# A decoder layer for 16 sequences: decay sums taken into the cross attention, the second feed-forward products and the last layer norm spread over two staging steps

## The chip, the cores and the metric

The kernel runs on one NeuronCore of a Trainium2 chip. TensorE (PE) multiplies matrices into eight banks of PSUM; VectorE (DVE), ScalarE (ACT) and GpSimd (POOL) work on tiles in SBUF, the first two on PSUM too; SyncE (SP) issues the DMAs. Every engine runs its own instructions in order and waits on semaphores for the others. The metric is the device time of one launch, in microseconds (us), median of the runs; less is better.

## What is computed

Sixteen sequences of 256 tokens with 256 features go through a gated delta-rule attention with three key and value pairs to a token, a cross attention over 77 context rows whose temperature comes from a small network on the statistics of its scores, and a feed-forward part; a layer norm follows each.

```python
# gated delta rule, 8 heads, 3 key/value pairs to a token
q = l2norm(short_conv(x @ Wq)) * d ** -0.5
k = l2norm(short_conv(x @ Wk)); v = short_conv(x @ Wv)      # silu inside short_conv
beta = 2.0 * sigmoid(x @ Wb)
g = -exp(A_log) * softplus(x @ Wa + dt_bias)
for each token:
    S = S * exp(g)
    for i in range(3):
        S = S + beta_i * k_i (v_i - k_i S)
    o = q S
o = rms_norm(o) * rms_weight * silu(x @ Wg)
x = layernorm(x + o @ Wo)
# cross attention: temperature t = exp(clip(net(mean, max, variance of the scores)))
x = layernorm(x + softmax(Q K^T / (2 t)) V @ Wo + bo)
# feed-forward
h = x @ W1 + b1
h = h + phase * w_imag * sin(theta + 0.1 * h) * 0.1
x = layernorm(x + relu(h) @ W2 + b2)
```

## The kernel before

Everything is float32 but some 32 by 32 blocks in float16. The sequences (batches `b`) follow one another. The recurrence of a batch is done in 8 chunks of 32 tokens (96 key rows). A software pipeline `chunks(b, steps)` takes its steps `c` from -3 to 7: step `c` holds the state work of chunk `c`, the inverse of chunk `c+1` ("back"), the powers of chunk `c+2` ("front") and the staging of chunk `c+3` ("stage"). So step -3 holds only the staging of chunk 0, and step -2 the staging of chunk 1 and the powers of chunk 0.

Between the steps of two batches stands `between(b)`: it interleaves the tail of batch `b` (output projection, cross attention, feed-forward) with the projections of batch `b+1`, `part(b + 1, 0)` to `part(b + 1, 6)`, 16 matmuls of 256 columns each (32 in the trace, where each float32 one counts twice) with a four-tap convolution. The eighth projection, the gate (`EARLY`, number 7), is done in quarters inside step -2. All orders are written out by hand, engine by engine, each engine having its own copy of the same program; POOL, ACT, PE and DVE each have their `chunks` and `between`. Three batches stand in a loop body (`UNROLL`), which begins behind step -3 of its first batch.

What stands around the change, in the order of PE: the scores, the temperature network `tail_net` (L1217 to L1222), part 3, the transposes of the weights `tail_weights` (L1233), parts 4 to 6 with the values and their output, the transposes of x2 (`tail_x2`, L1257), the first feed-forward products `tail_ffn` (L1268), the decay sums `decays` (L887 to L896), then step -3, which takes in the four quarters of the second feed-forward products `tail_ffn_out` (L1278, handed in as `mid`), then step -2 with the gate quarters (L871). The decay sums are seven matmuls that have 32 rows of weights each and fill bank 3, whose exponentials ACT takes (`e_in`, `e_out`), and four more of 512 columns into banks 5, 4, 6 and 7 (`SEG_BANKS`), whose exponentials are `e_seg` (L533). On ACT the sines of the feed-forward part precede these exponentials; on DVE `activate` (L1687, L1689) makes a quarter of the feed-forward activations, `fraction` (L1697, L1699) the fractions that the sines need, `roots_in` (L1432 to L1439) the scales of the keys, `n_and_weights` (L1483) half of a chunk's matrix X each time, and `tail_last` the last layer norm (L1613 to L1625), whose root POOL takes (`norm_root`, L439). On POOL `squares` (L344) feeds the norm products of PE (`norms_k`, `norms_q`, L932 and L938), `decays` (L355, L359) masks the exponentials for X, and `one_plus` (L365) prepares the second power. `dots` (L950) are the key products, in two groups that share bank 2; `powers` (L984) are chains of small products, with a copy on ACT (L587), a transpose (L1490) and a sum (L1498) on DVE between two of them. `first_turned` (L576), `blocks` (L568) and `stage_v` (L559) of ACT stand between X and the first power.

## Time and profile before

| | |
|---|---|
| median of 3 runs | 4650.26 us (4649.38 to 4656.36) |
| the profiled execution | 4652.36 us, span 4650.6 us |
| busy: PE, DVE, ACT, POOL | 4120.3, 3302.3, 2858.1, 2071.9 us |
| share of the span: PE, DVE, ACT, POOL | 89%, 71%, 61%, 45% |
| the chain that ended last | PE 70%, issue 10%, ACT 8%, DVE 7%, POOL 3% |
| mean granted clock of TensorE | 0.901 |

"Busy" is time in which an instruction ran on the engine. The chain is followed back from the last instruction, at each step to what released it. The granted clock is 1.0 at 2.4 GHz and 0.5 at 1.2 GHz; no other level stands in this trace. "Idle before <-releaser" is the idle time of an engine ahead of a group of instructions and what ended it.

### The profile page before, as it was taken

The numbers are of one execution on the slowest core, as the hardware profiler recorded it, in microseconds if no ns is written. First come the engines' busy times: TensorE is split into PE (matmuls) and PEld (weight loads), VectorE is DVE, ScalarE is ACT, GpSimd is POOL, SyncE is SP. The second block draws the span as 40 slices with busy tenths as digits, with TensorE's granted clock in tenths as the row PEclk, the third lists the DMA queues.
The fourth block names the chain that finished last, engine by engine and source line by source line (L and its number), as shares of the span: only waits on it lengthen the run. The fifth ranks groups of instructions, "written<-read, shape, count | busy, mean of one in ns | idle before, by whom it ended". The sixth has DMA issues, their size and how long they took to land.

```text
span 4650.6 us, 168739 instructions
## 1 busy us (share of the span) xinstructions
PE 4120.3 (89%) x67680; PEld 3541.6 (76%) x67680; DVE 3302.3 (71%) x9272; ACT 2858.1 (61%) x7669; POOL 2071.9 (45%) x2135
## 2 busy tenths in 40 slices
PE   6988989889898898988889888898988989889896
PEld 5877868777787777877778677786877868778685
DVE  5777767767678676777766767678676777766774
ACT  5665656656566565666655666566665666656664
POOL 3635435354353534535344363453634436354360
PEclk9898989989898898988989888898898989989897
DMA  3021110201102011020110201102011020110200
GB/s 121 4 67 34 34 68 13 67 26 42 60 13 76 17 42 60 16 73 17 50 52 15 75 15 50 52 15 75 15 50 52 16 86 4 59 42 24 69 5 20
DMA packets 42274, 196.60 MB, mean 42 GB/s; under 512 B 5744, under 2 KB 20352, under 8 KB 20864
## 3 DMA queue, kind: packets, MB, share of 16 engines
q1 hardware_dynamic: 41472, 185.50, 11.9%
q8 instruction: 552, 9.04, 0.8%
q14 instruction: 250, 2.05, 0.1%
HBM read 181.29 MB, written 4.19 MB: 40 GB/s over the span
## 4 chain that ended last, share of the span: by engine, by line
PE 70%; issue 10%; ACT 8%; DVE 7%; POOL 3%; DMA 1%; SPq 0%; POOLq 0%; DVEq 0%; ACTq 0%
PE bank L871 14%; PE bank L1043 6%; PE bank L950 5%; PE bank L1051 5%; PE bank L1090 5%; PE bank L984 5%; PE bank L1072 3%; PE bank L1268 3%; PE bank L1082 2%; PE bank L902 2%; ACT state_all L520 2%; DVE co L1406 2%; PE bank L1063 2%; PE bank L1023 2%; PE bank L932 2%
## 5 line engine op out<-in xcount | busy, mean ns | idle before, releaser
L871 PE MATMUL bank<-xT,w_part 128*128 128x256 f32 x4096 | 1037.9, 413 | 7.4 <-issue 2.5
L871 PEld LDWEIGHTS bank<-xT,w_part 128*128 128x128 f32 x4096 | 836.4, 208 | 154.2 <-DVE co L1406 15.2
L1406 DVE SCALAR_TENSOR_TENSOR co<-bank,conv_w,co 128x253 f32<-128x253 f32 (+2 forms) x2016 | 795.9, 470 | 42.9 <-ACT co L508 42.9
L508 ACT ACTIVATE co<-bank,conv_w 128x256 f32<-128x256 f32 x896 | 364.9, 482 | 252.2 <-PE bank L871 251.8
L332 POOL TENSOR_TENSOR state_all<-state_all 128x512 f32<-128x512 f32 x112 | 142.0, 1268 | 754.0 <-ACT state_all L520 754.0
L984 PE MATMUL bank<-desk 32*32 32x64 f16 (+1 forms) x15360 | 269.7, 188 | 158.5 <-ACT desk L576 102.7
L1490 DVE STREAM_TRANSPOSE desk<-desk 96x256 f16<-96x256 f16 x512 | 223.3, 436 | 228.8 <-ACT desk L587 221.6
L984 PEld LDWEIGHTS bank<-desk 32*32 32x32 f16 x15360 | 194.6, 94 | 242.2 <-issue 209.7
L587 ACT ACTIVATE desk<-bank 96x256 f16<-96x256 f32 x512 | 192.7, 376 | 300.0 <-PE bank L984 296.7
L400 POOL TENSOR_TENSOR r_and_v<-space,c_ones 32x256 f32<-32x256 f32 x384 | 276.8, 721 | 102.4 <-PE bank L1043 74.3
L370 POOL TENSOR_TENSOR space<-c_eye_b,space 96x256 f32<-96x256 f32 x128 | 93.0, 726 | 514.6 <-DVE space L1498 514.6
L599 ACT ACTIVATE r_and_v<-bank,vnorm 96x128 f32<-96x128 f32 x1024 | 287.6, 375 | 2.4 <-PE bank L1072 0.2
L1043 PE MATMUL bank<-state_all,r_and_v 128*128 128x128 f32 x2048 | 282.9, 282 | 5.3 <-DVE state_all L1461 5.2
L1461 DVE SCALAR_TENSOR_TENSOR state_all<-bank,e_in,r_and_v 128x128 f32<-128x128 f32 x1024 | 280.9, 335 | 7.6 <-PE bank L1090 6.5
L344 POOL TENSOR_TENSOR space<-space 128x1024 f32<-128x1024 f32 x96 | 186.3, 1940 | 224.2 <-ACT space L540 130.1
L412 POOL TENSOR_TENSOR rstd<-rs_in,minus_half 128x2 f32<-128x2 f32 x128 | 89.6, 700 | 423.6 <-DVE rs_in L1529 423.6
L1483 DVE SCALAR_TENSOR_TENSOR x_both<-bank,bneg,space 96x128 f32<-96x128 f32 x768 | 214.3, 338 | 75.2 <-PE bank L950 74.0
L1470 DVE SCALAR_TENSOR_TENSOR state_all<-state_all,e_in,bank 128x128 f32<-128x128 f32 x896 | 245.1, 332 | 20.5 <-PE bank L1051 20.5
L1043 PEld LDWEIGHTS bank<-state_all,r_and_v 128*128 128x128 f32 x2048 | 248.3, 191 | 13.6 <-DVE state_all L1461 8.3
L1051 PE MATMUL bank<-state_all 96*128 96x128 f32 x1792 | 256.0, 286 | 2.9 <-issue 2.8
L520 ACT ACTIVATE state_all<-bank,conv_w 128x253 f32<-128x253 f32 (+2 forms) x672 | 257.5, 507 | 0.0
L1505 DVE TENSOR_TENSOR state_all<-bank,kend 96x512 f32<-96x512 f32 x256 | 174.0, 680 | 115.2 <-PE bank L1051 89.3
(248 smaller groups left out, 10228.6 us busy)
## 6 DMA issues: line engine op xcount, KB each, us to landing
w_part<-in_w_parts SPq DMA_DIRECT2D x160, 1024.0 KB, 4.9
state_all<-in_x SPq DMA_DIRECT2D x16, 256.0 KB, 2.8
x_tok<-in_x SPq DMA_DIRECT2D x16, 256.0 KB, 2.7
out_x<-x SPq DMA_DIRECT2D x16, 256.0 KB, 2.2
ctx_sb<-in_ctx SPq DMA_DIRECT2D x16, 77.0 KB
w_o<-in_w_o SPq DMA_DIRECT2D x1, 1024.0 KB, 5.0
xwq<-in_xwq SPq DMA_DIRECT2D x1, 512.0 KB, 6.3
xwk<-in_xwk SPq DMA_DIRECT2D x1, 512.0 KB, 6.1
```

Of the source, the lines that this page charges most:

```text
L400: pool.tensor_tensor(R[r, :, BLK * k:BLK * k + BLK], rd32[r], ones[r, 0:BLK].unsqueeze(1).to_broadcast([BLK, H, BLK]), ALU.mult).then_inc( ...
L508: ins = A(co[:, i, :], src[:, j, :], ACT.Copy, scale=conv_w[:, i, CONV - 1:CONV])
L520: ins = A(tap[k][:, j, late_by:], src[:, j, 0:T - late_by], ACT.Copy, scale=conv_w[:, i, k:k + 1])
L599: ins = A(Vn[0:L, h, :], bank[6 + g][0:L, P * j:P * j + P], ACT.Copy, scale=vnorm[n % SLOTS][:, h:h + 1])
L871: ins = MM(bank[GATE_BANKS[q] if n == EARLY else 4 + q][:, T * j:T * j + T], w_part[e][:, k, o:o + DH], xT[:, k, :], start=(k == 0), stop= ...
L950: ins = MM(bank[2][0:L, P * j:P * j + P], kq[:, h, 0:L], kq[:, h, :], start=True, stop=True)
L984: ins = MM(bank[0][r, 2 * BLK * h + lo:2 * BLK * h + hi], Mp[cur][r, h], NR[cur][r, h, lo:hi], start=True, stop=True)
L1043: ins = MM(bank[6 + g][:, P * j:P * j + P], R[:, h, :], Wn[:, h, :], start=True, stop=True)
L1051: ins = MM(bank[6 + g][:, P * j:P * j + P], Ks[:, h, :], Y[0:L, h, :], start=True, stop=True)
L1406: v.scalar_tensor_tensor(o, src[:, j, 0:T - late_by], conv_w[:, tile, k:k + 1], o, ALU.mult, ALU.add).then_inc(s["tap_v"], 1)
L1461: ins = v.scalar_tensor_tensor(Wn[:, h, :], bank[6 + g][:, P * j:P * j + P], e_in[:, 0, c * H + h:c * H + h + 1], Vn[:, h, :], ALU.mult, A ...
L1470: ins = v.scalar_tensor_tensor(S[:, h, :], S[:, h, :], e_in[:, 1, c * H + h:c * H + h + 1], bank[6 + g][:, P * j:P * j + P], ALU.mult, ALU ...
```

## The change

Five things are moved; no arithmetic is changed.

- The decay sums of batch `b+1` go from behind the first feed-forward products to between `tail_net` and part 3, on PE and on ACT. They use banks 0 to 3 in place of 5, 4, 6 and 7. `tail_weights` of PE waits for their exponentials (`eseg_a`). The second half of the transposed weights `exT` goes to `x_both`.
- The second feed-forward products use banks 7 and 6 (`X3_BANKS`) in place of 1 and 0. Their first quarter stands behind the norm products of step -3, two behind the second dot group, the last behind the first power of step -2. The first feed-forward products take banks 2, 3, 0, 1.
- The gate quarters of step -2 move one power later each.
- On DVE the activations of the last two quarters stand inside step -3, and the last layer norm is cut into three pieces in step -2; `finish` (two fills of the state and a copy) goes behind step -3, and `tail_norm` into part 6. On POOL its root stands between `squares` and `decays` of chunk 1, and `one_plus` of chunk 0 moves into step -3.
- ACT copies the x2 transposes ahead of the tap products of part 6 (`late`), stages the values and half of chunk 1's keys in step -3. The loop now begins behind step -2.

PE between the temperature network (L1222, in the new numbers L1236) and part 3 (L871, L879). Before:

```order
L1220 MATMUL bank<-h,tw 128x16
L1222 MATMUL bank<-h,tw 128x16
L862 REGISTER_ALU
L845 ISA
L871 MATMUL bank<-xT,w_part 128x256 x4
```

After:

```order
L1234 MATMUL bank<-h,tw 128x16
L1236 MATMUL bank<-h,tw 128x16
...
L895 MATMUL bank<-gdec,c_upto 128x64
L896 MATMUL bank<-gdec,c_ones 128x64
L897 MATMUL bank<-gdec,c_after 96x64
L899 MATMUL bank<-beta,c_spread 96x64 x3
L906 MATMUL bank<-r_and_v,c_after 96x512 x4
L869 REGISTER_ALU
L852 ISA
L879 MATMUL bank<-xT,w_part 128x256 x4
```

The decay sums now stand ahead of part 3.

PE from the first feed-forward products (L1268, L1284) to the second dot group of step -3 and the first power of step -2 (L984, L994). Before:

```order
L1268 MATMUL bank<-space,w_part 128x256 x16
...
L891 MATMUL bank<-beta,c_spread 96x64 x3
L845 ISA
L896 MATMUL bank<-r_and_v,c_after 96x512
...
L1278 MATMUL bank<-w_part,desk 128x256 x4
L944 ISA
L950 MATMUL bank<-space 96x128 x4
L1275 REGISTER_ALU
```

After:

```order
L1284 MATMUL bank<-space,w_part 128x256 x16
L1183 ISA
...
L948 MATMUL bank<-c_ones,space 32x1 x8
...
L1297 MATMUL bank<-w_part,desk 128x256 x4
L957 ISA
L960 MATMUL bank<-space 96x128 x4
...
L994 MATMUL bank<-desk 32x32 x24
L1294 REGISTER_ALU
L1297 MATMUL bank<-w_part,desk 128x256 x4
L985 REGISTER_ALU
L994 MATMUL bank<-desk 32x64 x24
```

Dots and norm products follow the first feed-forward products directly, and quarters of the second products (L1297) stand between the staging work.

POOL in steps -3 and -2: squares of chunk 1 (L344, L345), root of the last layer norm (`rs_y`), masked decays of chunk 1 (L355, L356). Before:

```order
L359 TENSOR_TENSOR space<-desk,c_causal 96x8x32
L438 REGISTER_ALU
L439 TENSOR_TENSOR rs_y<-lnr,minus_half 128x2
...
L344 TENSOR_TENSOR space<-space 128x1024
L349 REGISTER_ALU
L355 TENSOR_TENSOR space<-desk,c_strict 96x8x96
```

After:

```order
L345 TENSOR_TENSOR space<-space 128x1024
L441 REGISTER_ALU
L442 TENSOR_TENSOR rs_y<-lnr,minus_half 128x2
L350 REGISTER_ALU
L356 TENSOR_TENSOR space<-desk,c_strict 96x8x96
L360 TENSOR_TENSOR space<-desk,c_causal 96x8x32
```

The root, and its wait for DVE's statistics, now stands ahead of the masked decays of chunk 1. The diff, cut to its core:

```diff
-        exT = desk[0:SK, 5120:5120 + ROWS * P].rearrange("p (r q) -> p r q", q=P)
+        exT = [u.rearrange("p (r q) -> p r q", q=P) for u in (desk[0:SK, 5120:5120 + XH * P], x_both[0:SK, 0:XH * P])]
...
-        FFN_BANKS = (3, 0, 1, 2)
-        FIRST_STEP, LATER_STEPS = (-SLOTS,), range(1 - SLOTS, CH)
+        FFN_BANKS = (2, 3, 0, 1)
+        FIRST_STEPS, LATER_STEPS = (-SLOTS, 1 - SLOTS), range(2 - SLOTS, CH)
         GATE_BANKS = (4, 3, 6, 7)
...
         EARLY = PARTS - 1
         FIRST, ROUND = 16 * (PARTS // 2), 16 * (STREAM // 2)
 
...
                         one_plus(m)
                     if stage:
                         squares(q)
+                        if c == 1 - SLOTS and mid:
+                            mid()
                         decays(q)
                     if back:
...
-                        if c == -SLOTS and mid:
-                            mid()
...
+                        if c == -SLOTS:
+                            one_plus(q)
                         key_roots(q)
...
+                if late and n == EARLY - 1:
+                    late()
...
-                if late:
+                if late and n < EARLY - 1:
                     late()
...
-                        if c == 1 - SLOTS:
-                            gate_out(b, 0)
...
                     if front:
                         power(1)
                         if c == 1 - SLOTS:
-                            gate_out(b, 1)
+                            gate_out(b, 0)
...
+                        if c == -SLOTS:
+                            act.wait_ge(s["conv_v"], (PARTS - 1) * b + PARTS)
+                            act.wait_ge(s["add_p"], ADDS * (PARTS - 1) * (b + 1))
+                            stage_v(0)
                         blocks(q)
+                        if c == -SLOTS:
+                            stage_kq(b, 1, (0, 1))
...
                         first_turned(q)
+                    if c == 1 - SLOTS:
+                        gate_out(b, 3)
...
                 for c in steps:
-                    if c == 1 - SLOTS:
-                        act.wait_ge(s["conv_v"], (PARTS - 1) * b + PARTS)
-                        act.wait_ge(s["add_p"], ADDS * (PARTS - 1) * (b + 1))
-                        stage_v(0)
                     step(c)
...
                 part(b + 1, 2, late=lambda: tail_net(b))
+                decays(b + 1)
                 tail_weights(b)
                 part(b + 1, 3)
...
                 tail_ffn(b)
-                decays(b + 1)
                 act.wait_ge(s["x2b_p"], 2 * b + 2)
-                chunks(b + 1, FIRST_STEP)
+                chunks(b + 1, FIRST_STEPS)
...
-                    if n == EARLY:
-
-                        pe.wait_ge(s["eseg_a"], 4 * b + 4)
-                        pe.wait_ge(s["gsum_a"], 2 * b + 2)
+                    if n == EARLY and not first(b):
+
+                        pe.wait_ge(s["hid_a"], 4 * b)
+                        if q >= 2:
+                            pe.wait_ge(s["yln_v"], 3 * TT * b)
...
-                pe.wait_ge(s["raw_a"], PARTS * BANKS * b + EARLY * BANKS)
...
-                    pe.wait_ge(s["hid_a"], 4 * b - 2)
+                    pe.wait_ge(s["qk_a"], 8 * b)
+                    pe.wait_ge(s["lt_v"], 2 * b - 1)
...
-                    conv_done((PARTS - 1) * b + EARLY - 1, SEG_BANKS[q] - 4)
+                    if SEG_BANKS[q] == 3:
+                        pe.wait_ge(s["gsum_a"], 2 * b + 2)
+                        pe.wait_ge(s["beta_s_a"], b + 1)
                     MM(bank[SEG_BANKS[q]][0:L, :], cst["after"][:], gtab[:, 16 * q:16 * q + 16, :], start=True, stop=True).then_inc(s["eseg_ps"], 1)
...
                     if front:
                         powers(0)
-                        if c == 1 - SLOTS:
-                            part(b, EARLY, banks=(0,))
+                        if c == 1 - SLOTS and mid:
+                            mid(3)
...
                     if stage:
-                        if c == -SLOTS and mid:
-                            mid(0, 1)
                         dots(q, 0)
-                        if c == -SLOTS and mid:
-                            mid(2)
                     if back:
                         across()
                     if stage:
                         if c == -SLOTS:
-                            pe.wait_ge(s["eseg_a"], 4 * b + 1)
+                            conv_done((PARTS - 1) * b + EARLY - 1, 1)
                         norms_k(q)
                         norms_q(q)
+                        if c == -SLOTS and mid:
+                            mid(0)
...
+                        if c == -1:
+                            pe.wait_ge(s["raw_a"], PARTS * BANKS * b + PARTS * BANKS)
                         values(0)
...
                     if stage:
+                        dots(q, 1)
                         if c == -SLOTS and mid:
-                            mid(3)
-                        dots(q, 1)
+                            mid(1, 2)
...
                     if front:
                         powers(4)
+                        if c == 1 - SLOTS:
+                            part(b, EARLY, banks=(3,))
...
                     if c == -SLOTS:
                         if mid:
-                            pe.wait_ge(s["hid_a"], 4 * b)
+                            pe.wait_ge(s["hid_a"], 4 * b - 3)
+                    if c == 1 - SLOTS and mid:
+                        pe.wait_ge(s["hid_a"], 4 * b)
                     if c == -1:
-                        pe.wait_ge(s["raw_a"], PARTS * BANKS * b + PARTS * BANKS)
+                        pe.wait_ge(s["raw_a"], PARTS * BANKS * b + EARLY * BANKS + 2)
                         pe.wait_ge(s["wt_p"], b + 1)
...
+            def tail_weights(b, more):
+
+                if more:
+                    pe.wait_ge(s["eseg_a"], 4 * b + 8)
...
             def tail_ffn_out(b, more, quarters):
                 pe.wait_ge(s["w_in0"], weights(b, PARTS + 1) if more else FIRST + ROUND * b + 16)
-                pe.wait_ge(s["hid_a"], 4 * b + 4)
+                if more:
+                    conv_done((PARTS - 1) * (b + 1) + EARLY - 1, 2)
+                    conv_done((PARTS - 1) * (b + 1) + EARLY - 1, 3)
+                    pe.wait_ge(s["raw_a"], PARTS * BANKS * (b + 1) + EARLY * BANKS)
                 for q in quarters:
                     pe.wait_ge(s["act_v"], 4 * b + q + 1)
                     for t in range(TT):
                         for f in (2 * q, 2 * q + 1):
-                            ins = MM(bank[(1, 0)[t]][:, 0:D], hid[:, f, P * t:P * t + P], fw2[:, f, :], start=(f == 0), stop=(f == FT - 1))
+                            ins = MM(bank[X3_BANKS[t]][:, 0:D], hid[:, f, P * t:P * t + P], fw2[:, f, :], start=(f == 0), stop=(f == FT - 1))
...
                 tail_ffn(b, more)
-                decays(b + 1)
-                chunks(b + 1, FIRST_STEP, lambda *quarters: tail_ffn_out(b, more, quarters))
+                chunks(b + 1, FIRST_STEPS, lambda *quarters: tail_ffn_out(b, more, quarters))
...
                         sums(1)
+                        if c == 1 - SLOTS and mid:
+                            mid[2]()
                     if state and not last:
                         new_state(0)
                     if stage:
                         roots_in(q)
+                    if c == 1 - SLOTS and mid:
+                        mid[3]()
...
                         n_and_weights(0)
+                        if c == -SLOTS and mid:
+                            mid[0]()
...
                         sums(3)
+                    if c == 1 - SLOTS and mid:
+                        mid[4]()
                     if stage:
                         n_and_weights(1)
+                        if c == -SLOTS and mid:
+                            mid[1]()
...
                     if stage:
-                        if c == -SLOTS and mid:
-                            mid()
                         turned(q)
+                        if c == -SLOTS:
+                            finish(b)
...
-                for q in range(4):
+                for q in range(2):
                     activate(q)
-                    if q < 2:
-                        fraction(q + 2)
+                    fraction(q + 2)
                 if more:
-                    finish(b + 1)
-                    chunks(b + 1, FIRST_STEP, lambda: tail_last(b))
+                    rest = [lambda: activate(2), lambda: activate(3), lambda: last_sums(b), lambda: norm_ends(b, 2), lambda: last_out(b)]
+                    chunks(b + 1, FIRST_STEPS, rest)
...
+            def last_sums(b):
+                norm_sums(b, 2, [bank[k][:, 0:D] for k in X3_BANKS], x2b, (s["x3_ps"], 2 * b + 1), s["x2b_p"])
+
+            def last_out(b):
                 v.wait_ge(s["stored"], 16 * b + 16)
-                layer_norm(b, 2, [bank[k][:, 0:D] for k in (1, 0)], x2b, x3, s["x3_v"], (s["x3_ps"], 2 * b + 1), s["x2b_p"])
+                norm_out(b, 2, x3, s["x3_v"])
...
-                tail_norm(b)
-                part(b + 1, 6)
+                part(b + 1, 6, mid=lambda: tail_norm(b))
                 tail_ffn(b, more)
```

## Rows read from the trace of the kernel before

**Rows 1.** Timeline of PE, seam into batch 2: start, us, operation, [idle before <-releaser]
```profile
632.66 0.66 PE L1257 MATMUL bank<-c_ident,space 128*128 128x128 f32 x4
...
636.35 8.86 PE L1268 MATMUL bank<-space,w_part 128*128 128x256 f32 x32 [3.03 <-ACT space L749]
...
646.31 3.62 PE L896 MATMUL bank<-r_and_v,c_after 32*96 32x512 f32 x8
...
649.86 5.41 PE L1278 MATMUL bank<-w_part,desk 128*128 128x256 f32 x16
...
660.76 1.11 PE L950 MATMUL bank<-space 128*96 128x128 f32 x8 [0.23 <-DVE x_both L1483]
...
667.81 0.40 PE L984 MATMUL bank<-desk 32*32 32x32 f16 x24 [5.93 <-ACT desk L576]
...
668.36 3.75 PE L871 MATMUL bank<-xT,w_part 128*128 128x256 f32 x8 [0.15 <-issue]
...
676.06 0.65 PE L932 MATMUL bank<-c_ones,space 128*32 128x1 f32 x45
...
677.21 1.97 PE L871 MATMUL bank<-xT,w_part 128*128 128x256 f32 x8
...
684.06 0.70 PE L995 MATMUL bank<-space,desk 32*32 32x32 f32 x48 [1.45 <-DVE space L1498]
```

**Rows 2.** Timeline of ACT, the same seam.
```profile
633.52 2.29 ACT L520 ACTIVATE state_all<-bank,conv_w 128x253 f32<-128x253 f32 x6
...
635.64 0.65 ACT L749 ACTIVATE space<-bank 128x512 f32<-128x512 f32 x1
...
650.88 1.28 ACT L528 ACT_TABLE_LOAD   x1
...
663.07 1.27 ACT L568 ACTIVATE desk<-x_both 32x256 f32<-32x256 f32 x3 [8.45 <-DVE x_both L1483]
```

**Rows 3.** Timelines of DVE and POOL, the same seam.
```profile
643.91 0.88 DVE L1687 SCALAR_TENSOR_TENSOR desk<-desk,coef 128x256 f32<-128x256 f32 x2
...
652.27 0.43 DVE L1689 TENSOR_SCALAR desk<-desk 128x512 f32<-128x512 f32 x1
...
658.68 0.16 DVE L1432 TENSOR_SCALAR epsq<-bank 128x2 f32<-128x2 f32 x1 [4.77 <-PE bank L938]
...
659.58 1.12 DVE L1483 SCALAR_TENSOR_TENSOR x_both<-bank,bneg,space 96x128 f32<-96x128 f32 x4
...
662.96 0.74 DVE L1613 TENSOR_TENSOR space<-bank,space 128x256 f32<-128x256 f32 x2
...
664.99 0.70 POOL L439 TENSOR_TENSOR rs_y<-lnr,minus_half 128x2 f32<-128x2 f32 x1 [7.47 <-DVE lnr L1622]
...
675.34 1.59 POOL L355 TENSOR_TENSOR space<-desk,c_strict 96x768 f32<-96x768 f32 x1
```

**Rows 4.** Timeline of PE, the cross attention ahead of that seam.
```profile
568.00 2.95 PE L1206 MATMUL bank<-space 32*128 32x78 f32 x32 [2.36 <-ACT desk L715]
...
586.57 9.88 PE L871 MATMUL bank<-xT,w_part 128*128 128x256 f32 x32
...
600.00 6.50 PE L1233 MATMUL bank<-c_ident,desk 128*77 128x128 f32 x32 [3.55 <-DVE desk L1676]
...
606.33 13.98 PE L871 MATMUL bank<-xT,w_part 128*128 128x256 f32 x64
```

**Rows 5.** Stretches: us, busy of PE, PEld, DVE, ACT, POOL, then PEclk, DMA.
```profile
362.10:366.80 4.70, 4.70 (x21) 2.31 (x20) 4.60 (x8) 2.69 (x7) 2.20 (x1) 1.00 0.67 225
...
366.90:370.20 3.30, 3.30 (x8) 2.67 (x9) 3.18 (x8) 2.97 (x7) 0.00 (x0) 0.50 0.00 0
...
4384.40:4387.60 3.20, 3.20 (x8) 2.58 (x9) 3.05 (x8) 3.01 (x7) 0.00 (x0) 0.50 0.00 0
...
585.30:592.00 6.70, 6.34 (x17) 4.96 (x18) 5.29 (x14) 1.77 (x3) 2.17 (x3) 0.50 0.00 0
```

**Rows 6.** Timeline of ACT where the loop jumps back, into batch 3.
```profile
957.39 1.28 ACT L559 ACT_TABLE_LOAD   x1 [2.83 <-issue]
```

More of the change, by code:

```diff
@@ L1304, in between @@
                 tail_net(b)
+                decays(b + 1)
                 part(b + 1, 3)
-                tail_weights(b)
+                tail_weights(b, more)
                 part(b + 1, 4)
```

55 lines of the change are left out of this document (32 added, 23 removed).

## The prediction

> **What bounds the kernel now.** I read first the page: PE is busy for 89% of the span and the chain that ended last lies on it for 70%, so the question is where PE waits or runs at the lower clock. Then I read the timelines of one seam, where one batch ends and the next is staged, one engine at a time. All times of the sum are those of the seam into batch 2. It runs from the end of the x2 transposes (632.66 + 0.66 = 633.3) to the first error products of step -1 (684.06), 50.7 us [rows 1]. PE has little to do in it. At full clock a set of 32 records of 256 columns takes 7.0 (13.98 for 64) [rows 4]; first products, second products and gate are one set each, 21.0; the four dot groups take about 0.9 each, two norm groups 0.65, five powers 0.4 to 0.6 [rows 1], about 28 together, and the decay sums 4.7 (645.2 to 649.86). So some 18 us are waits and lower clock. They are seen in four places. PE waits 3.03 for ACT's copy of the x2 transposes, which stands behind six tap products of 2.29 [rows 1, 2], and the first products after it take 8.86. The second products right after the decay sums take 5.41 for half a set. From 661.9 to 667.81 PE waits 5.93 for the first power, while DVE does the last layer norm (662.96, its end gated by POOL's root at 664.99) ahead of the transpose that the power needs [rows 1, 3]. The first gate quarter then takes 3.75, a later one 1.97 [rows 1].
>
> In the cross attention PE has one hole of 3.55 ahead of the weight transposes at 600.00, which DVE ends [rows 4].
>
> **The seam without the decay sums.** Counted on from 633.3.
>
> *First products.* ACT copies x2 before the tap products, so at 633.5 and not at 635.64 [rows 2]: they start at 634.2 in place of 636.35. The wait falls from 3.03 to 0.9, so I take full clock: 7.0, end 641.2. The tap products come 0.65 later, and POOL's sums behind them and then its squares; that puts the norm products at an estimated 642.6 to 643.4, in place of 642.2 straight behind the dots. The first quarter of the second products (1.75, a quarter of a set) ends at 645.2.
>
> *DVE.* Its last activation ended at 652.27 + 0.43 = 652.7 [rows 3]. It now starts 2.1 earlier, is fed 1.9 faster (7.0 against 8.86), and two activations of 0.88 + 0.43 = 1.3 come later: 646.1. Roots and the first half of X take 2.0 (658.68 to 659.58 + 1.12) [rows 3], so X releases bank 2 at 648.1; PE has waited 2.9. Second dots to 649.0, then two quarters of second products to 652.5. DVE meanwhile: activation to 649.4, second half of X to 650.5, activation to 651.8. ACT's blocks take 1.27 [rows 2], to 651.8; two activations of the next keys, the transpose and the copy behind them are an estimate of 1.3, so the first power starts at 653.1. The two table loads of 1.28 that ACT had here (the one at 650.88 [rows 2], and one ahead of the gate quarters [rows 6]) are gone, since no exponential is left between the two silu stretches.
>
> *Step -2.* Power 0.4, last quarter 1.75, power 0.6, gate quarter 1.9, dots 0.9, norms 0.7: 659.4. From here on one chain runs through four engines: roots 0.9 (658.68 to 659.58), variance 0.6 (an estimate; 662.96 to 664.99 holds sums, statistics and variance), POOL's root 0.7, masked decays 2.3 (1.59 and an estimate of 0.7 for the smaller second half), half of X 1.1, dots 0.9, power 0.4, last gate quarter 1.9: 668.2. The other powers and gate quarters fit beside it. Some dozen handovers that I counted as nothing are worth another 0.5: 668.7, or 35.4 after 633.3. I use 35.5.
>
> Against it stand 50.7 here, and 50.7 - 1.9 = 48.8 in seams whose first products run at full clock. I take 50: **14.5 us gained per seam**. Step -1 and later steps are as before. The jump back of the loop moves behind step -2; where it stands now ACT lost 2.83 to it [rows 6], and I let it cost the same at the new place, so it is no term; bounds, by that row, 3 us either way for each of four jumps, 12 us in all.
>
> **The decay sums in the cross attention.** They start where part 3 started, 0.3 later for DVE's first clip, at 586.9. How long they take depends on the clock. The granted clock there is 0.50 from 585.3 to 592.0 [rows 5], while part 3 ran, and that part took 9.88 in place of 7.0 [rows 4]. At 0.50 the sums take twice 4.7, 9.4, to 596.3. Do they bring the clock back, as part 3 did? In the seam PE was busy with them without a gap (4.70 of 4.70) at 1.00, and right behind them the clock was 0.50 (366.9 to 370.2, and 4384.4 to 4387.6: first and last of 15 seams, all alike) [rows 5]. So these matmuls of 32 rows do not even hold the clock, and I take it that they do not raise it. Part 3 then begins at 596.3 at half clock and takes some 8.6 (7.0, and half of 3.3 lost): 604.9 in place of the 600.0 at which the transposes began [rows 4]. The exponentials on ACT push DVE's softmax back by some 2, which hides behind part 3. What follows the transposes depends on ACT's tap products of part 3, which shift alike. **Loss: 4.9, with 0 to 1.7 for a slow start of part 4; I take 5.** Bounds: 1 where the clock returns under the sums, 7 where all of part 3 and part 4's start run slow.
>
> The Trainium skill, "TensorE: Matmul & The Clock Gate", Part 1, says that the clock gate goes by how busy PE has been, and that sustained work opens it. By that rule the sums would open it; the trace does not agree, since behind 4.70 us of unbroken sums the clock was down. No sentence of the sum needs the page; its result is the first rival.
>
> **Sum.** 15 seams by 14.5 - 5 = 9.5 are 143 us. The profiled execution took 4652.4 and 4652.4 - 143 = 4509; it stands 2.1 above the median of the runs, so 4507. First batch and last tail lose or gain some 2 us at most. The bank exchanges cost nothing: banks 7 and 6 are free once part 6 is convolved, which DVE has done before its first activation (643.91 before the change [rows 3], some 4 earlier now), banks 0 to 3 once the temperature is read. The weights' DMAs keep their triggers, which come a few us earlier.
>
> **Rivals.**
> 1. The sums count as work for the clock (the page's rule): full clock returns at 592 as it did under part 3. Sums to 594.1, part 3 to 601.1, loss 1; the hole of 3.55 is filled, and the transposes that took 6.50 after it [rows 4] no longer start slow. 13.5 x 15 = 203: 4447. For it: part 3 raised the clock from the same place. Against it: rows 5. Chance 0.2.
> 2. The clock falls inside the new seam. PE's wait of 2.9 for X is as long as waits that brought half clock (2.36 before score products that took 2.95 [rows 4]; 3.03 before the first products). Two quarters and the powers behind would take 3.5 more, and DVE's chain 1 more by waits: 14.5 - 4.5 - 5 = 5, 75 us: 4575. Chance 0.14.
> 3. Slower. The last layer norm now sits ahead of chunk 1's masked decays on POOL, and behind the fourth second-feed-forward quarter. If ACT's last sines or DVE's queue deliver that quarter late, everything from the norm products on shifts with it, where before only a transpose waited. Point from which it decides: the quarter ending 9.5 us behind the 655 computed here. With 12 late: 2.5 x 15, 4690. For it: the single chain through four engines. Against it: DVE has nothing else of length ahead of it. Chance 0.04.
> 4. The change does not do what it says: the sums wait where they stand now for another bank, and the seam keeps its length because the first power is bound by DVE's queue anyway: 4650. Against it: the banks above. Chance 0.03.
>
> **How the numbers follow.** The forecast has 0.59, rivals 0.2, 0.14, 0.04, 0.03. The range takes in rivals 1 and 2 and the bound of the jumps: 4432 to 4580. Within 0.2% (about 9 us) a measurement of this kernel cannot be told from no change. Faster: 0.59 + 0.2 + 0.14 = 0.93; same 0.03; slower 0.04.
>
> **What would show it.** The x2 transposes to the error products: 35.5 and no wait of 3 us before the first products. The granted clock under and behind the sums: 0.50 through them if I am right, 1.00 in part 3 from its start if rival 1 is. The transposes of the weights 5 us later against the network than before. In step -2, POOL's root followed at once by the masked decays. The forecast is wrong if the seam is over 40 or the cross attention loses under 2.

## The result and the profile after

| | before | after |
|---|---|---|
| median of the runs | 4653.31 us (4649.38 to 4661.19) | 4585.85 us (4581.18 to 4594.91) |
| ratio, 95% interval | | 0.9855 (0.9834 to 0.9876) |
| the profiled execution | 4652.36 us | 4585.56 us, span 4583.8 us |
| mean granted clock | 0.901 | 0.906 |

The change makes the kernel faster by 67 us. 143 were forecast, so less than half of it came. The ratios further down are to runs of the kernel before taken beside each kernel's own; their medians lie between 4653 and 4677 us. The next table tells where the forecast and the result part. Each number is a mean over the 15 batches that have a successor, worked out from the first and last PE records of each stretch.

| stretch, us a batch | before | after | forecast | measured |
|---|---|---|---|---|
| end of the network to the weight transposes | 13.40 | 18.25 | +4.9 | +4.85 |
| weight transposes | 5.76 | 6.41 | 0 | +0.65 |
| from there to the values | 13.85 | 14.68 | +0.1 | +0.83 |
| end of the x2 transposes to the error products (the seam) | 51.51 | 40.48 | -14.5 | -11.03 |
| from there to step 0's first products with the state (L1043, L1053) | 20.67 | 19.78 | 0 | -0.89 |
| the rest of steps 0 to 7 | 122.54 | 123.97 | 0 | +1.43 |

The sum is -4.2 a batch in place of -9.5, or some 63 us; the rest comes from the first batch and the last tail. Two terms were wrong: the seam by 3.5, the cross attention by 1.3.

PE in the cross attention ahead of batch 2, which answers to [rows 4] (start, busy us, line, operation, rows and columns of weights, count, idle time before and its releaser):

```profile
592.02 7.08 PE L906 MATMUL bank<-r_and_v,c_after 32*96 32x512 f32 x8
599.03 9.41 PE L879 MATMUL bank<-xT,w_part 128*128 128x256 f32 x32
608.28 1.91 PE L1249 MATMUL bank<-c_ident,desk 128*77 128x128 f32 x16
612.10 2.02 PE L1249 MATMUL bank<-c_ident,desk 128*77 128x128 f32 x16 [1.91 <-ACT desk L746]
```

The same in windows (columns: stretch, length, busy time of PE, of its weight loads, DVE, ACT and POOL, granted clock, DMA share, GB/s), as in [rows 5]:

```profile
589.83:599.03 9.20, 9.20 (x20) 4.19 (x21) 8.23 (x17) 2.81 (x8) 0.51 (x1) 0.50 0.00 0
599.03:608.28 9.25, 9.25 (x33) 7.74 (x33) 7.33 (x9) 5.35 (x9) 0.00 (x0) 0.75 0.00 0
```

The sums take 9.2 us at 0.50, and part 3 after them begins at half clock: 9.4 in place of 7.0. PE never waits there. This is the step as forecast (9.4 and 8.6).

The 1.91 ahead of the second sixteen transpose records is new. In the kernel before, all 32 stand in one row without a gap, behind the hole of 3.55 [rows 4]. Now the hole is filled and the transposes follow part 3 directly (608.28). ACT's tap products of part 3, which stand ahead of its copies of the turned weights, start 0.93 behind the transposes, where they started 0.50 ahead of them. The first line is of the kernel before (transposes from 600.00), the others are of the kernel after:

```profile
599.50 2.34 ACT L520 ACTIVATE state_all<-bank,conv_w 128x253 f32<-128x253 f32 x6
609.21 2.29 ACT L525 ACTIVATE state_all<-bank,conv_w 128x253 f32<-128x253 f32 x6
611.34 2.07 ACT L746 ACTIVATE desk<-bank 77x512 f32<-77x512 f32 x4
```

All 15 batches have this wait now, at 1.91 each; before, none has it.

The seam on PE, which answers to [rows 1]; it begins at 640.95:

```profile
641.80 7.17 PE L1284 MATMUL bank<-space,w_part 128*128 128x256 f32 x32 [0.85 <-ACT space L756]
654.99 3.57 PE L1297 MATMUL bank<-w_part,desk 128*128 128x256 f32 x8 [3.48 <-DVE desk L1729]
660.29 1.11 PE L960 MATMUL bank<-space 128*96 128x128 f32 x8 [1.73 <-DVE x_both L1499]
680.44 0.70 PE L1005 MATMUL bank<-space,desk 32*32 32x32 f32 x48
```

The first products start 0.85 after the transposes and run at full clock, as forecast. Then the first quarter of the second products waits 3.48 for DVE's activation and takes 3.57 for 1.75 of work, and the second dots start 19.3 after the transposes; the forecast had 14.8. DVE and POOL beside it, which answers to [rows 3]:

```profile
645.59 1.65 DVE L1739 SCALAR_TENSOR_TENSOR desk<-state_all,desk 128x512 f32<-128x512 f32 x1
647.34 1.46 DVE L1737 TENSOR_SCALAR state_all<-desk 128x512 f32<-128x512 f32 x1
648.84 2.26 DVE L1739 SCALAR_TENSOR_TENSOR desk<-state_all,desk 128x512 f32<-128x512 f32 x1
651.02 3.45 DVE L1727 SCALAR_TENSOR_TENSOR desk<-desk,coef 128x256 f32<-128x256 f32 x2
654.85 0.42 DVE L1737 TENSOR_SCALAR state_all<-desk 128x512 f32<-128x512 f32 x1
655.30 0.69 DVE L1739 SCALAR_TENSOR_TENSOR desk<-state_all,desk 128x512 f32<-128x512 f32 x1
655.91 0.87 DVE L1727 SCALAR_TENSOR_TENSOR desk<-desk,coef 128x256 f32<-128x256 f32 x2
658.22 0.15 DVE L1448 TENSOR_SCALAR epsq<-bank 128x2 f32<-128x2 f32 x1
```

```profile
647.25 1.27 POOL L337 TENSOR_TENSOR co<-co,state_all 128x512 f32<-128x512 f32 x1
648.48 2.07 POOL L345 TENSOR_TENSOR space<-space 128x1024 f32<-128x1024 f32 x1
650.51 1.05 POOL L354 TENSOR_TENSOR desk<-c_ones 32x256 f32<-32x256 f32 x1
651.53 1.58 POOL L356 TENSOR_TENSOR space<-desk,c_strict 96x768 f32<-96x768 f32 x1
653.08 0.71 POOL L360 TENSOR_TENSOR space<-desk,c_causal 96x256 f32<-96x256 f32 x1
```

Read the DVE rows as pairs: the same line appears once beside POOL and once after 653.79, where POOL is idle. L1739 takes 2.26 and then 0.69, two of L1727 take 3.45 and then 0.87, L1737 takes 1.46 and then 0.42. Look also at the ends: 647.34 + 1.46 is 648.80, just behind the end of POOL's L337 (648.52); 648.84 + 2.26 is 651.10, just behind the end of L345 (650.55). Both began during a POOL instruction and ended 0.28 and 0.55 behind it. No idle time stands in these rows, so a view of DVE's waits shows nothing here: the time hides in the durations.

**Theory 1**, from this: POOL's instructions hold up the DVE instructions that work from SBUF to SBUF. Its rival: DVE is late by its feed from ACT and PE. **Theory 2**: the cross attention loses what it loses because the sums, 32 rows of the array in use, do not bring the clock back. Its rival: the waits ahead of the sums, or the gaps, set the clock.

### The profile page after: what moved, and what is told of

It is laid out like the page before. It is cut to its first block, busy times and chain, and to the rows that moved or that the text cites. A ratio compares the mean times of both kernels' runs of the same rounds, so it can differ in the third digit from the quotient of the medians.

```text
span 4583.8 us, 168825 instructions
## 1 busy us (share of the span) xinstructions
PE 4123.9 (90%) x67680; PEld 3516.6 (77%) x67680; DVE 3363.3 (73%) x9272; ACT 2832.6 (62%) x7638; POOL 2086.3 (46%) x2135
## 4 chain that ended last, share of the span: by engine, by line
PE 70%; issue 11%; ACT 7%; POOL 7%; DVE 4%; DMA 1%; SPq 0%; POOLq 0%; DVEq 0%; ACTq 0%
PE bank L879 15%; PE bank L1053 6%; PE bank L1061 5%; PE bank L960 5%; PE bank L1100 5%; PE bank L994 4%; PE bank L1082 3%; PE bank L1092 3%; PE bank L912 2%; ACT state_all L525 2%; PE bank L906 2%; PE bank L1073 2%; PE bank L1033 2%; PE bank L1005 2%; PE bank L1036 2%
## 5 line engine op out<-in xcount | busy, mean ns | idle before, releaser
L879 PE MATMUL bank<-xT,w_part 128*128 128x256 f32 x4096 | 1005.7, 405 | 3.1 <-DVE beta L1399 1.2
L879 PEld LDWEIGHTS bank<-xT,w_part 128*128 128x128 f32 x4096 | 824.1, 205 | 158.6 <-issue 27.5
L1425 DVE SCALAR_TENSOR_TENSOR co<-bank,conv_w,co 128x253 f32<-128x253 f32 (+2 forms) x2016 | 797.4, 470 | 106.8 <-ACT co L511 106.8
L994 PE MATMUL bank<-desk 32*32 32x64 f16 (+1 forms) x15360 | 265.6, 187 | 60.6 <-POOL desk L366 22.1
L994 PEld LDWEIGHTS bank<-desk 32*32 32x32 f16 x15360 | 191.0, 93 | 144.1 <-issue 111.6
L1053 PE MATMUL bank<-state_all,r_and_v 128*128 128x128 f32 x2048 | 282.9, 282 | 5.3 <-DVE state_all L1477 5.2
L960 PE MATMUL bank<-space 128*96 128x128 f32 x1536 | 219.9, 289 | 44.0 <-DVE x_both L1499 40.5
L1053 PEld LDWEIGHTS bank<-state_all,r_and_v 128*128 128x128 f32 x2048 | 248.2, 191 | 13.6 <-DVE state_all L1477 8.3
```

The lines of the kernel that those rows point to most:

```text
L879: ins = MM(bank[GATE_BANKS[q] if n == EARLY else 4 + q][:, T * j:T * j + T], w_part[e][:, k, o:o + DH], xT[:, k, :], start=(k == 0), stop= ...
L960: ins = MM(bank[2][0:L, P * j:P * j + P], kq[:, h, 0:L], kq[:, h, :], start=True, stop=True)
L994: ins = MM(bank[0][r, 2 * BLK * h + lo:2 * BLK * h + hi], Mp[cur][r, h], NR[cur][r, h, lo:hi], start=True, stop=True)
L1053: ins = MM(bank[6 + g][:, P * j:P * j + P], R[:, h, :], Wn[:, h, :], start=True, stop=True)
L1425: v.scalar_tensor_tensor(o, src[:, j, 0:T - late_by], conv_w[:, tile, k:k + 1], o, ALU.mult, ALU.add).then_inc(s["tap_v"], 1)
```

## The experiments on DVE beside POOL

**More work on POOL (pool_more).** Chunk 0's masked decays are made three more times, into a place that nobody reads before it is written again.

```diff
@@ decays(q) on POOL, behind the two masks
+                    if q == 0:
+                        for k in range(3):
+                            if k > 0:
+                                pool.wait_ge(s["again_p"], 3 * b + k)
+                            pool.tensor_tensor(r_and_v[0:L, H * P:H * P + H * L].rearrange("s (h t i) -> s h t i", t=TOK, i=NHH),
...
+                                               ALU.mult).then_inc(s["again_p"], 1)
```

> Kernel after, in which POOL makes the masked decays of chunk 0 (1.58 us) three more times into a part of SBUF that nobody reads. Theory 1 (POOL's work on SBUF stretches the DVE instructions that read two SBUF operands): between 645.05 and 658.22 of the changed kernel DVE ran instructions that take 7.0 us elsewhere in 13.2 us, so it lost 6.1 us beside 9.8 us of POOL work, 0.6 a microsecond. 4.7 us more of POOL reach over the last sine fractions: the roots of chunk 0 come 2 to 3 us later, the seam (end of the x2 transposes to the first error products) takes 42 to 43 us in place of 40.5, the kernel 4610 to 4635. Rival (DVE is late because it waits for ACT or PE): DVE's L1727, L1737 and L1739 keep their durations, and since POOL idles 10 us behind chunk 0's decays the kernel keeps 4586.

Measured: 4651.11 us, ratio to before 0.9968 (0.9951 to 0.9986); the kernel after has 0.9855. The seam takes 45.1 in place of 40.5. DVE, and POOL's added line, in the same seam:

```profile
655.42 6.32 DVE L1735 SCALAR_TENSOR_TENSOR desk<-desk,coef 128x256 f32<-128x256 f32 x2
661.77 1.69 DVE L1737 TENSOR_SCALAR desk<-desk 128x512 f32<-128x512 f32 x1
663.83 0.69 DVE L1747 SCALAR_TENSOR_TENSOR desk<-state_all,desk 128x512 f32<-128x512 f32 x1
```

```profile
658.15 5.02 POOL L366 TENSOR_TENSOR r_and_v<-desk,c_strict 96x768 f32<-96x768 f32 x3
```

Work that no one waits for costs 4.6 us a seam, and L1735 and L1737 do not keep their durations: the rival is out. The size was underrated: DVE's roots come 4.1 later for 5.0 of added POOL work, nearly one for one, not 0.6. DVE's L1737 ends at 663.46, 0.29 behind POOL's last added instruction (663.17), and from then on all rows have their usual lengths. So DVE waits for POOL's whole instruction, and for several where they follow one another without a pause: the first of the two L1735 took 4.59. The Trainium skill, "SBUF — State Buffer", under "Who interferes with whom", says that VectorE and GpSimd share a pair of SBUF ports, which VectorE's instruction needs when it has two SBUF inputs or runs in a 2-port mode, and that one of them holds the pair for a whole instruction while the other is blocked. The trace agrees, with L1737's end 0.29 behind POOL's.

**Less work beside DVE (pool_clear).** POOL makes chunk 0's masked decays ahead of the last norm of the cross attention and the squares behind it.

```diff
@@ chunks(b, steps, mid) on POOL
-                        squares(q)
+                        if not (mid and c == -SLOTS):
+                            squares(b, q)
...
-                        decays(q)
+                        if not (mid and c == -SLOTS):
+                            decays(b, q)
...
@@ between(b, more) on POOL
...
+                    pool.wait_ge(s["av_ps"], 2 * b + 2)
+                    decays(b + 1, 0)
                 tail_norm(b)
                 if more:
+                    squares(b + 1, 0)
                     part(b + 1, EARLY - 1)
```

> Kernel after, in which POOL makes chunk 0's masked decays ahead of the cross attention's last layer norm (its idle 3.7 us there) and the squares of chunk 0 right behind that norm, so that from 648.5 on POOL does nothing beside DVE's sine fractions and activations. Theory 1: L1727 back to 0.44 us each, L1739 to 0.69 and L1737 to 0.42 from there on, only those under the tap sums stay long; roots of chunk 0 about 4 us earlier; seam 36 to 37.5 us in place of 40.5; kernel 4525 to 4545. Rival (DVE waits for others, or POOL's work only takes its own time): seam 40, kernel 4580 to 4590.

Measured: 4545.62 us, ratio 0.9739 (0.9711 to 0.9768). The seam takes 37.0, and DVE has its old lengths from 645.35 on (two instructions ahead of that, 1.65 and 1.45, still run beside the tap sums):

```profile
645.35 0.69 DVE L1745 SCALAR_TENSOR_TENSOR desk<-state_all,desk 128x512 f32<-128x512 f32 x1
645.96 0.88 DVE L1733 SCALAR_TENSOR_TENSOR desk<-desk,coef 128x256 f32<-128x256 f32 x2
```

```profile
647.35 1.99 PE L1303 MATMUL bank<-w_part,desk 128*128 128x256 f32 x8 [0.25 <-DVE desk L1735]
652.66 1.11 PE L966 MATMUL bank<-space 128*96 128x128 f32 x8 [3.31 <-DVE x_both L1505]
```

PE's wait of 3.48 for the first activation is gone (0.25), and the second dots start 15.2 after the transposes, where the forecast had 14.8. In the three seams that keep full clock from the first products to the gate the whole takes 35.3; the forecast had 35.5. In the other 12 the clock is 0.50 for 3.4 to 6.8 us behind the wait of 3.31, which is what rival 2 of the prediction described. Theory 1 holds, and it accounts for 3.5 of the seam's miss of 5.0 (40.5 and 37.0, forecast 35.5); the rest is this half clock and, in four seams, the loop's jump.

**The sums alone (decays_alone).** The kernel before, with nothing changed but the place of the decay sums and what that needs (banks, the second half of the transposed weights).

```diff
...
@@ between(b, more) on PE
                 tail_net(b)
+                decays(b + 1)
                 part(b + 1, 3)
...
                 tail_ffn(b, more)
-                decays(b + 1)
                 chunks(b + 1, FIRST_STEP, lambda *quarters: tail_ffn_out(b, more, quarters))
```

> Kernel before with one part of the change alone: the decay sums and their exponentials stand between the temperature network and part 3, in banks 0 to 3; second feed-forward products, gate products and last layer norm stay where they were. Theory: the cross attention loses 6.3 us a batch as in the kernel after. The seam loses the 4.7 us of sums and the half clock behind them (1.8), but POOL's squares and masked decays, no longer held by the sums, now run beside DVE's activations and give 1 to 3 us back: seam 45.5 to 48 in place of 51.5. Sum per batch between 2.8 slower and 0.3 slower, ratio 1.001 to 1.009. Rival (the sums are what the change earns by, as they leave a path PE bounds): seam 41 to 44, ratio 0.985 to 0.995.

Measured: 4726.72 us, ratio 1.0118 (1.0092 to 1.0143), slower than either theory said. The cross attention loses 6.2, and the seam goes only from 51.5 to 50.4. PE, DVE and POOL in that seam:

```profile
666.49 5.31 PE L1282 MATMUL bank<-w_part,desk 128*128 128x256 f32 x16 [5.10 <-ACT desk L762]
```

```profile
658.07 2.26 DVE L1703 SCALAR_TENSOR_TENSOR desk<-state_all,desk 128x512 f32<-128x512 f32 x1
660.44 2.87 DVE L1701 TENSOR_SCALAR state_all<-desk 128x512 f32<-128x512 f32 x1
```

```profile
657.71 2.08 POOL L344 TENSOR_TENSOR space<-space 128x1024 f32<-128x1024 f32 x1
660.76 1.57 POOL L355 TENSOR_TENSOR space<-desk,c_strict 96x768 f32<-96x768 f32 x1
```

Where the sums stood, PE now waits 5.10 for ACT's last copy of the first products, which stands behind a sine that waits for DVE's L1703. The sums had filled that time. They had also held POOL back. In the kernel before POOL's squares waited 6.78 for the small sums, and its masked decays 5.84 for the exponentials:

```profile
646.65 2.20 POOL L344 TENSOR_TENSOR space<-space 128x1024 f32<-128x1024 f32 x1 [6.78 <-PE bank L891]
654.69 0.60 POOL L353 TENSOR_TENSOR desk<-c_ones 32x256 f32<-32x256 f32 x1 [5.84 <-ACT desk L533]
```

Without that both run at once, beside DVE's fractions. There the two DVE rows lose 4.0 us (2.26 and 2.87 for 0.69 and 0.43), most of the 5.10. What the sums' move would be worth without this collision, no run shows. As it is, the move alone costs some 55 us by the ratio (43 to 67 by its interval), 3.7 a batch. If the parts add, the others, the spread of the second products, the gate and the norm, earn some 120; no run measured them apart.

## The experiments on the clock

**128 rows in the cross attention (sums_rows128).** The weights of the four large sums get 96 rows of zeros, and the sums read 128 rows.

```diff
...
-        "after": m > tok[None],
+        "after": np.concatenate([m > tok[None], np.zeros((P - TOK, L))]),
...
-                    MM(bank[SEG_BANKS[q]][0:L, :], cst["after"][:], gtab[:, 16 * q:16 * q + 16, :], start=True, stop=True).then_inc(s["eseg_ps"], 1)
+                    MM(bank[SEG_BANKS[q]][0:L, :], cst["after"][:], gtab_all[:, 16 * q:16 * q + 16, :], start=True, stop=True).then_inc(s["eseg_ps"], 1)
```

> Kernel after, in which the four matmuls of 512 columns of the decay sums read 128 rows, of which 96 have weights of zero; place, columns, waits and results are the same. Theory 2 (32 rows in use do not bring the clock back): the granted clock returns to 1.00 under these matmuls, as it did under part 3 before the change; sums and part 3 take 14 to 15.5 us together in place of 18.6, the weight transposes start 3 to 4.5 us earlier, kernel 4520 to 4545. Rival (the waits ahead of the sums set the clock for that long whatever runs, or columns and gaps count): half clock to the middle of part 3 as now, kernel 4580 to 4590.

Measured: 4543.91 us (4524.95 to 4555.33), ratio 0.9726 (0.9693 to 0.9758).

```profile
585.78 5.95 PE L907 MATMUL bank<-r_and_v,c_after 128*96 128x512 f32 x8
591.57 7.07 PE L880 MATMUL bank<-xT,w_part 128*128 128x256 f32 x32
```

The large sums take 5.95 in place of 7.08 and part 3 takes 7.07 in place of 9.41: the clock is back at 1.00 when part 3 begins. Sums and part 3 take 15.0, the transposes start 3.1 earlier as a mean. Theory 2 holds. The seam is 0.9 longer as a mean (41.4): in seven of the 15 the clock stays at 0.50 for 13.6 us there, in the kernel after in two, and in the rest 3.4 to 6.8 in both.

**128 rows in the old place (before_rows128).** The same edit to the kernel before.

> Kernel before, in which the four matmuls of 512 columns of the decay sums, in their old place behind the first feed-forward products, read 128 rows (96 of them with weights of zero). Theory 2 (these matmuls do not hold the clock because only 32 rows are in use): the stretch of 0.50 right behind the sums (366.9 to 370.2 and in all 15 seams) is gone, the second feed-forward products behind them take 3.6 to 3.8 for two quarters in place of 5.41. The 1.8 us earned are mostly given back in the wait for the first power, which DVE's last layer norm ends: ratio to before 0.993 to 1.000. Rival (the clock falls there for another reason, the small sums or the wait ahead of them): 5.41 stays, ratio 1.000.

Measured: 4614.11 us, ratio 0.9872 (0.9850 to 0.9894), a larger gain than expected. Beside [rows 5] (0.50 behind the sums), in the same seam; the first line is of the kernel before, the others are of this one:

```profile
366.83 5.37 PE L1278 MATMUL bank<-w_part,desk 128*128 128x256 f32 x16
362.50:367.27 4.77, 4.77 (x21) 2.60 (x21) 4.67 (x8) 2.69 (x7) 2.20 (x1) 1.00 0.65 222
367.27:370.73 3.46, 3.46 (x18) 3.02 (x17) 3.28 (x9) 3.11 (x7) 0.00 (x0) 1.00 0.00 0
367.27 3.62 PE L1279 MATMUL bank<-w_part,desk 128*128 128x256 f32 x16
```

The place, the neighbours and the busy time are those of before, only the rows differ, and the clock stays at 1.00 behind the sums in all 15 seams. The Trainium skill, "TensorE: Matmul & The Clock Gate", Part 1, has the clock go by how busy PE has been; here 4.70 of 4.70 us busy [rows 5] were followed by 0.50 and 4.77 of 4.77 by 1.00, so its words do not tell these two apart, and the measurement decides. The mean seam takes 48.9 in place of 51.5, so the 1.8 are not given back in the wait for the first power, against what was expected. This edit, without any move, earns about as much as the whole change.

**Sums between the quarters of part 3 (sums_interleaved).** The small sums stay, the four large ones stand one ahead of each quarter.

```diff
...
-                part(b + 1, 3)
+                part(b + 1, 3, ahead=lambda q: segments(b + 1, (q,)))
```

> Kernel after, in which the small decay sums stay ahead of part 3, but the four matmuls of 512 columns stand one ahead of each quarter of part 3 (and so do their exponentials on ACT, behind the softmax's). Theory 2: the quarters, on all 128 rows, bring the clock back in the second quarter; sums and part 3 together take 14.5 to 16 us in place of 18.6; the weight transposes start 3 to 4 us earlier; kernel 4525 to 4550. Rival (the sums take the clock down wherever they stand): each of the four pairs runs at half clock, 18 us or more together, kernel 4580 to 4600.

Measured: 4572.38 us, ratio 0.9813 (0.9778 to 0.9847), which overlaps the interval of the kernel after: no difference can be told. Two batches of one run, first a quick one (17.0 us from the network to the transposes), then the slowest (22.3):

```profile
588.19 3.78 PE L881 MATMUL bank<-xT,w_part 128*128 128x256 f32 x8
591.90 1.25 PE L910 MATMUL bank<-r_and_v,c_after 32*96 32x512 f32 x2
593.08 1.99 PE L881 MATMUL bank<-xT,w_part 128*128 128x256 f32 x8
...
1159.75 3.78 PE L881 MATMUL bank<-xT,w_part 128*128 128x256 f32 x8
...
1165.41 3.78 PE L881 MATMUL bank<-xT,w_part 128*128 128x256 f32 x8
1169.12 1.09 PE L910 MATMUL bank<-r_and_v,c_after 32*96 32x512 f32 x2
```

In the first the clock comes back behind one quarter, in the second behind three. The time to the transposes goes from 16.7 to 22.3; its mean is 18.5, and 18.25 in the kernel after. The expectation of 3 to 4 us was wrong: mixed with sums of 32 rows the quarters bring the clock back late and unevenly. Why one batch differs from another was not settled.

## The corrections together

**Both (clear_rows128).** POOL cleared and 128 rows, on the kernel after.

> Kernel after with both corrections: POOL's decays and squares of chunk 0 ahead of the seam, and 128 rows in the four large decay sums. If the two causes are separate, the gains add: 48 us (clear) and 40 to 50 us (rows) below the kernel after, ratio to before 0.957 to 0.965. If they stand for the same time (both only change when the clock is half), the ratio stays at 0.970 to 0.974.

Measured: 4479.75 us, ratio 0.9579 (0.9557 to 0.9601). From the network to the values the cross attention takes 35.7 (39.4 after, 33.0 before), the seam 37.4. The two gains apart, 0.0116 and 0.0129, make 0.0245; together they are 0.0276. So they add within the intervals, and the two causes are separate.

**DVE's order (clear_order).** The roots and the first half of X ahead of the second activation.

```diff
-                for q in range(2):
-                    activate(q)
-                    fraction(q + 2)
+                activate(0)
+                fraction(2)
...
+                    def second():
+                        activate(1)
+                        fraction(3)
...
```

> The kernel with both corrections, and on DVE the roots of chunk 0 and the first half of its X ahead of the second activation and the last fraction. PE's wait of 3.31 us for that half, the longest left in the seam, falls to about 1.5; the second quarter of the second products may then wait for its activation in its place. Gain 0.5 to 1.5 us a seam: ratio to the kernel before 0.002 to 0.005 below that of the kernel with both corrections. Rival (the sines come late by what the roots take): no gain.

Measured: 4469.94 us, ratio 0.9565 (0.9539 to 0.9591). By the profile the wait of 3.31 is 0.99 and the next quarter waits 1.35, the seam takes 35.9 in place of 37.4; by the times the two kernels cannot be told apart.

**POOL's order in step -2 (decays_first).** Chunk 1's masked decays ahead of the last norm's root.

```diff
                         if c == 1 - SLOTS and mid:
                             mid()
-                        if not (mid and c == -SLOTS):
-                            decays(b, q)
...
+                        if not (mid and c == -SLOTS):
+                            decays(b, q)
                         if c == 1 - SLOTS and mid:
                             mid()
```

> The kernel clear_order, and in step -2 POOL makes chunk 1's masked decays ahead of the last layer norm's root instead of behind it; POOL idles some 4 us between the squares and that root. Theory (the chain of step -2, roots, variance, POOL's root, masked decays, X, dots, still sets the seam's end by PE's last wait of 1.02 us for X): that wait goes, the seam takes 34.5 to 35.2 us in place of 36.0, ratio to the kernel before 0.002 to 0.004 below that of clear_order. Rival (PE is bound there by its own gate quarters): seam 36, same ratio.

Measured: 4440.21 us, ratio 0.9531 (0.9509 to 0.9554). The last dots, first in clear_order with their wait of 1.02, then here without it:

```profile
662.16 1.11 PE L967 MATMUL bank<-space 128*96 128x128 f32 x8 [1.02 <-DVE x_both L1506]
648.30 1.04 PE L967 MATMUL bank<-space 128*96 128x128 f32 x8
```

The seam takes 35.1. The chain that the prediction followed through four engines did set the seam's end, by about 1 us. This is read from the seams; by the times the intervals of the two kernels still overlap.

**Copies ahead of tap products (turned_first).** ACT takes the first four groups of turned weights ahead of part 3's tap products.

```diff
...
-                part(b + 1, 3)
-                tail_turned(b)
+                part(b + 1, 3, early=lambda: tail_turned(b, range(4)))
+                tail_turned(b, range(4, 8))
```

> The kernel decays_first, and on ACT the first four copies of the turned softmax weights stand ahead of part 3's tap products (2.29 us) instead of behind them. Theory: PE's wait of 1.9 us between the fourth and the fifth group of weight transposes, which the kernel before had too, goes, and with it the half clock behind it: the transposes take 4.0 to 4.5 us in place of 6.0, ratio to before 0.006 to 0.009 below that of decays_first. Rival (POOL's sums of part 3, fed 2 us later, hold part 4's last quarter back as long): no gain.

Measured: 4413.45 us, ratio 0.9465 (0.9444 to 0.9487), 3.9% of before's time under the kernel after.

```profile
581.24 3.68 PE L1258 MATMUL bank<-c_ident,desk 128*77 128x128 f32 x32
587.01 1.99 PE L888 MATMUL bank<-xT,w_part 128*128 128x256 f32 x8 [0.30 <-DVE co L1434]
```

The transposes take 3.7 in place of 6.2; part 4 now waits 0.3 twice for its convolutions. The expectation took PE's wait inside the transposes for one that the kernel before had too. The trace of before shows none in any of the 15 batches. The wait came with the change, so this edit corrects a third thing that the change brought.

## Why the prediction was wrong, point by point

- *First products.* Right: 0.85 and 7.17 (forecast 0.9 and 7.0).
- *DVE, the step that failed.* "It now starts 2.1 earlier, is fed 1.9 faster ... and two activations ... come later: 646.1." The subtraction left out that POOL's tap sums, squares and masked decays come to lie beside these rows; it had moved POOL's sums and squares for the norm products, but put their cost to DVE at nothing. By that sum the roots begin 12.8 after the transposes (646.1 less 633.3); they began 17.3 after them (658.22 less 640.95), and 13.1 in pool_clear. A row of before showed it, 2.00 for an instruction that takes 0.43 in [rows 3], beside POOL's squares:

```profile
647.14 2.00 DVE L1689 TENSOR_SCALAR desk<-desk 128x512 f32<-128x512 f32 x1
...
646.65 2.20 POOL L344 TENSOR_TENSOR space<-space 128x1024 f32<-128x1024 f32 x1 [6.78 <-PE bank L891]
```

- *The seam's sum.* Forecast 35.5, measured 40.5, and 35.3 in pool_clear's undisturbed seams, so the rest of that working (power, gate, chain of step -2) stands. The baseline of 50 was 1.5 low (51.5), which gave a part of the miss back: 11.0 gained of 14.5. It was taken from seams of 48.8 and 50.7; the four seams of before that hold the loop's jump take 53.4 to 58.1.
- *Removing the sums.* The working counted 4.7 us of sums and the half clock behind them as time that the seam gets back. In decays_alone the seam gets back 1.1: a wait of 5.10 for ACT behind DVE took their place, most of it again DVE's time lost beside POOL.
- *Cross attention.* The mechanism was right and so was its first term (4.85 for 4.9). Of "0 to 1.7 for a slow start of part 4" 0.1 was taken; transposes and part 4's start lost 1.5 together. That makes 6.3 for 5. Here the step that failed is "ACT's tap products of part 3, which shift alike": against the transposes they did not shift alike, and PE waits 1.91 for the copy behind them.
- *Rival 1* (the sums bring the clock back) is out: 0.50 through them, and part 3 after them at 0.75. *Rival 2* gave the time nearly (4575 for 4585.85), and the clock did fall in the seam (3.57 for a quarter), but behind a wait of 3.48 that POOL made, and POOL's collision is in no term of the rival; its time was met by luck. In pool_clear, where that wait is gone, the fall that it described does come in 12 of 15 seams, and in seven of them the seam takes 36.3 to 36.5 for 35.3.
- *Loop jump.* As assumed: the seam that holds it is longer after too (41.7 to 42.3 where most others take 39.4 or 39.5).
- *Steps 0 to 7.* +1.43 there and -0.89 ahead of them were in no term. In both kernels the length of these steps goes from 119 to 129 with the stretches of half clock: 118.8 to 120.5 without any, 124.5 to 125.4 with 10.2 us of it. As a mean they hold 5.9 us of it before and 8.2 after; why more, no run shows.

## What to carry to other kernels

Before a gap is filled or emptied, ask what the work in it holds back: the sums kept POOL away from DVE, and their removal brought a collision that stands in durations and not in DVE's idle time. A filled gap, too, had a use: the hole ahead of the transposes had let ACT's tap products start before them. In a sum of durations, take each from a row in which the same neighbours run as will run at the new place; the same line with two lengths in one trace is the sign. Work that leaves most rows of the array unused can cost time behind itself too (in the kernel before the seam is 2.6 us longer with the large sums on 32 rows than on 128), and zero weights in the unused rows are a cheap test of that.

## What the runs showed of the hardware beyond what was expected

- Where both work in SBUF, DVE waited for POOL's whole instructions, one after the other: a DVE instruction of L1727 has a median of 475 ns and a maximum of 3057 in after, beside three POOL instructions that follow one another without a pause, and the same line has 4596 in pool_more, beside four. From there on a semaphore stands between POOL's added instructions, and a DVE instruction came in behind each. DVE's convolution line (L1425 of after), which reads a bank, has 445 to 482 ns in all its 2016 instructions, with POOL's tap sums beside 610 of them.
- Matmuls of the same columns and duration left the clock at 0.50 with 32 rows and at 1.00 with 128, of which 96 held zeros, in 15 of 15 seams. The expectation had that direction, but not that the ratio of the kernel before would fall to 0.9872 by it.
